# Order of the first gathers, weight fetches and score broadcast in the expert stage of a small language-model tower

### What is the reference?

```python
probs = softmax(x @ Wg + bg)                      # 8 experts
top_p = max(probs); expert = argmax(probs)        # one expert for each token
h = gelu(x @ W1[expert] + b1[expert])             # 192 -> 768
y = (h @ W2[expert] + b2[expert]) * top_p         # 768 -> 192
v = clip(y @ Wv + bv, -3, 3)
scores = sigmoid(x @ Wm + bm)
mask = scores >= top_k(scores, 204)[-1]           # in each batch row
gr, gi = diagonal_of_inverse(tridiagonal(v) - 1j) # in each batch row
feats = clip(stack([gr, gi]) * mask, -10, 10)
out = x_in + y + bk_scale * (feats @ Wo + bo)
```

### What was edited?

The order of three kinds of requests is altered. GpSimd issues the weights of slots 0 and 1, then waits for the row list, issues the gathers of slots 0 to 3, and then the weights of slots 2 and 3. SyncE requests the spread scores only once TensorE has done the first matmuls of two slots (`up_done` at 2). The filler matmuls that TensorE does between the row list and the first slot go from 50 to 24.

```diff
@@ block.sync
                 sp.wait_ge(s_out, 16)
+                sp.wait_ge(up_done, 2)
                 for b in range(B):
                     sp.dma_start(mem["score_all"][:, b, :], ...).then_inc(s_out, 16)
                 sp.dma_start(mem["score2"][:, :, :], ...).then_inc(s_out, 16)
@@ block.gpsimd
                 pool.wait_ge(table_ready, 1)
-                for s in range(DEEP):
+                for s in range(2):
                     weights(s)
                 pool.wait_ge(source_ready, 1)
                 for s in range(DEEP):
                     gather(s)
+                for s in range(2, DEEP):
+                    weights(s)
                 pool.wait_ge(index_ready, 1)
@@ block.tensor
                 pe.wait_ge(source_ready, 1)
-                keep_busy(50)
+                keep_busy(24)
                 pe.wait_ge(sT_ready, 1)
                 turn(0)
                 turn(1)
```

### What did one profiled run look like?

The page is one execution under the profiler, slowest core; times in us unless marked ns, Lnnn a source line. Parts: engine busy times, 40 slices in busy tenths (PEclk is TensorE's granted clock), DMA queues, the critical chain, the costliest instruction groups (busy, mean ns, idle before and its releaser), DMA issues. The chain is left out here.

```text
span 1189.6 us, 20845 instructions
## 1 busy us (share of the span) xinstructions
PE 1035.6 (87%) x7601; PEld 556.1 (47%) x7601; DVE 809.9 (68%) x2047; ACT 616.9 (52%) x956; POOL 361.8 (30%) x412
## 2 busy tenths in 40 slices
PE   2988989998989889988988889988996799999987
PEld 2775322333333333323322222326884788888843
DVE  3775777786787677767866797723336259888855
ACT  6111466477768676775866678883321133333301
POOL 5533023303431342125135100021102256555500
PEclk9876599799999999999999899998997899999989
DMA  6450013001220122013104100000226621223242
GB/s 149 105 120 25 1 50 98 29 24 40 61 86 15 51 86 61 5 50 99 51 19 123 39 1 2 2 1 29 71 76 201 260 83 46 84 84 119 92 121 106
DMA packets 61702, 82.21 MB, mean 69 GB/s; under 512 B 20234, under 2 KB 50047, under 8 KB 59879
## 3 DMA queue, kind: packets, MB, share of 16 engines
q1 hardware_dynamic: 46568, 55.42, 15.3%
q0 software_dynamic: 10896, 23.97, 7.2%
q10 hardware_dynamic: 4144, 1.58, 0.5%
HBM read 91.53 MB, written 26.53 MB: 99 GB/s over the span
## 5 line engine op out<-in xcount | busy, mean ns | idle before, releaser
L767 ACT ACTIVATE probs<-PSB 128x1024 f32<-128x1024 f32 x480 | 410.7, 901 | 155.9 <-PE PSB L732 153.9
L807 DVE TENSOR_REDUCE piece_max<-PSB 128x1 f32<-128x512 f32 (+3 forms) x720 | 376.9, 576 | 83.9 <-PE PSB L716 42.8
L712 PE MATMUL PSB<-KT,QT 48*128 48x512 f16 (+3 forms) x840 | 262.1, 366 | 60.0 <-DVE piece_max L807 26.4
L732 PE MATMUL PSB<-QT,KT 50*128 50x512 f16 x960 | 279.4, 363 | 10.5 <-ACT probs L767 9.4
L748 PE MATMUL PSB<-probs,VG 128*32 128x512 f32 (+3 forms) x1920 | 238.1, 569 | 0.0
L712 PEld LDWEIGHTS PSB<-KT,QT 48*128 48x128 f16 x840 | 69.4, 95 | 271.2 <-DVE piece_max L807 124.3
L682 POOL TENSOR_SCALAR_AFFINE_SELECT probs<-probs 128x512 f32<-128x512 f32 x96 | 60.9, 635 | 389.3 <-ACT probs L767 386.6
L1359 ACT ACTIVATE hidden<-PSB,expert_w 128x128 f32<-128x128 f32 x234 | 64.6, 375 | 165.0 <-PE PSB L1266 165.0
L804 DVE CUSTOM_DVE_ANT_0 above_first<-PSB,above_first 128x512 f32<-128x512 f32 x120 | 79.6, 688 | 62.8 <-ACT above_first L775 44.7
L732 PEld LDWEIGHTS PSB<-QT,KT 50*128 50x128 f16 x960 | 78.7, 95 | 60.6 <-ACT probs L767 49.1
L775 ACT ACTIVATE above_first<-PSB 128x512 f32<-128x512 f32 x120 | 67.5, 595 | 59.8 <-PE PSB L706 48.6
(11 more groups left out here) (287 smaller groups left out, 1441.9 us busy)
## 6 DMA issues: line engine op xcount, KB each, us to landing
rope<-in_rope SPq DMA_DIRECT2D x24, 512.0 KB, 3.4
parts<-rotated_split SPq DMA_DIRECT2D x48, 256.0 KB, 2.4
QT<-parts SPq DMA_DIRECT2D x144, 32.0 KB, 1.9
KT<-parts SPq DMA_DIRECT2D x144, 32.0 KB, 1.8
h_rows<-H SPq DMA_DIRECT2D x8, 384.0 KB, 3.4
x_rows<-VALL SPq DMA_DIRECT2D x8, 384.0 KB, 2.6
VALL<-h_rows SPq DMA_DIRECT2D x4, 768.0 KB, 8.2
out_h<-AO SPq DMA_DIRECT2D x6, 512.0 KB, 2.7
```

The source lines that it names most:

```text
L712: mm = pe.matmul(bank[:, 0:w], QT[at, r % 2, pr, q0:q0 + P], KT[at, r % 2, pr, k0:k0 + w], start=True, stop=kc != c)
L732: mm = pe.matmul(sbank(pr)[:, par, q0:CH], KT[at, r % 2, pr, j * P:(j + 1) * P], QT[at, r % 2, pr, c * CH + q0:(c + 1) * CH], start=True, ...
L767: act.activation(probs[:, step % NBUF, 2 * pr:2 * pr + 2, q0:CH], sbank(pr)[:, :, q0:CH], ACT.Exp, scale=1.0 / HD ** 0.5).then_inc(p_full, 1)
L807: dve.tensor_reduce(tops[:, h * CT + qt, kc:kc + 1], ring(item)[:, 0:piece_width(c, qt, kc)], AX.X, ALU.max).then_inc(ring_free, 1)
```

### What were the times without the change?

| | before |
|---|---|
| median of three runs | 1190.43 us |
| profiled execution, its own time | 1191.36 us |
| span of the profiled execution | 1189.6 us |
| mean granted TensorE clock | 0.928 |
| TensorE matmul busy | 1035.6 us (87%) |
| VectorE busy | 809.9 us (68%) |
| ScalarE busy | 616.9 us (52%) |
| GpSimd busy | 361.8 us (30%) |
| bytes moved by DMA | 82.21 MB |

### What was expected?

The prediction took a chain of dependent steps, with the second gather's late landing, to bound the kernel. It summed 6.5 + 1 - 0.5 = 7 us off 1190.4, giving 1183.4 us, range 1176 to 1191.

### What happened to the run time?

Faster: a run takes 0.6% less time than it did.

| | before | whole change | ratio, 95% interval |
|---|---|---|---|
| median, 20 runs of each | 1190.2 us | 1186.8 us | 0.994 [0.9912, 0.9967] |
| second set, 22 and 12 runs | 1185.69 us | 1188.42 us | 1.001 [0.9981, 1.004] |
| third set, 23 and 12 runs | 1187.1 us | 1183.45 us | 0.9997 [0.9965, 1.003] |
| profiled execution, its own time | 1191.36 us | 1172.89 us | |
| span of the profiled execution | 1189.6 us | 1171.1 us | |

The first ratio leaves out the runs that lie far above the fastest of their kernel (10 of the 20 after); by the medians of all runs it is 1186.8 / 1190.2 = 0.9971, or 3.4 us, and by their means 1184.7 / 1189.3, or 4.6 us.

What follows compares the result with a forecast made beforehand.

Steps and rivals of the forecast that it cites:

- the earlier start: At the first slot: second gather lands at 935.7, first matmuls near 936.2 instead of 942.69, 6.5 us earlier.
- The queue and the broadcast: At the second gather: four weight fetches ahead and the score broadcast on the wire make it land 10.14 us after issue.
- Plus 1 to 1.6 us if the clock holds: At the first slot's matmuls, 2.77 us for twelve at granted clock 0.81: a further 1 to 1.6 us, 1 us summed.
- worst case: Filler ends early, late weights starve slots 2 and 3, three slots at low clock: 4 us lost, 1194 us; slower 0.02.
- Cutting the filler gains nothing by itself: Before the first slot: going from 50 matmuls (5.63 us) to 24 only clears TensorE by 933.2, no gain itself.
- TensorE may wait 0 to 2 us for the weights of slots 2 and 3: At slots 2 and 3: weights issued after four gathers, landed by 948.5; wait 0 to 2 us, 0.5 us off the sum.
- The delay of the scores: At the score broadcast, asked for near 941: free, since the scores are first read at 974.14.
- one price for every execution: From row list to first slot: timings of one trace taken for every run, 7 us off 1190.4.

Runs made afterwards that it cites:

- second set: The whole change run again against the kernel before, on the same chip as the repeat of the new order alone: 1188.42 us against 1185.69, ratio 1.001.
- third set: The whole change run once more beside the kernel before, which was also timed against itself: 1183.45 us against 1187.1, ratio 0.9997.
- first trace: First profiled execution of the whole change (new order, held broadcast, 24 fillers) against the kernel before: 1172.89 us against 1191.36.

### Why the prediction of 1183.4 us was near, and where its steps failed

A slot is 128 token rows of one expert; the row list says which rows go to which slot, and the gathers that fetch the rows can start only when it is made. The main cause of what was measured: in the kernel before, the second slot's token rows wait for two things at once, the weight fetches of slots 2 and 3, which stand ahead in their own queue, and the 2 MB score broadcast in another queue of the same DMA engines. With both moved behind the gathers the second gather lands in 3.4 us instead of 10.1, and the first slot starts 5.4 us after the row list instead of 12.4. That 7.0 us was forecast as 6.5 and is still there at the sixth slot (29.9 us after the list against 37.5) and at the end of the span (252.3 against 259.3). The measured time fell by less, 3.4 us by the medians of the first 20 runs of each kernel and 4.6 us by their means, and by nothing measurable in two later sets of runs (ratios 1.001 and 0.9997, with intervals that hold 1). The traces make one reason plausible: most of the saving is there only in executions where the row list is made at full clock.

**Luck in the sum.** The forecast added 6.5 us for the earlier start and 1 us for the clock and took off 0.5 us for late weights, 7 us in all, and one pair of traces gives 7.0 us from the list to the end. The terms did not come out so: the start gained 7.0, the clock 0.2, and the wait moved to another slot. The start itself was near by two errors that nearly cancel: the landing of a gather is counted from the start of its issue (932.02 + 10.14 is the 942.16 us at which the transpose began), so the 0.96 us of issue that was added to 2.7 us is in it already, and the gather then took 3.38 us and not 2.7.

**The queue and the broadcast, right, but it takes both.** The prediction named the fetches ahead and the broadcast as what holds the second gather. With the broadcast held back and the four fetches left, the first slot started 9.8 us after the list; with the fetches moved and the broadcast left, 9.3; with neither changed 12.4; with both, 5.4 to 6.0. By the start of the sixth slot the single steps had won 1.8 and 3.3 us, and the two together 7.6 and 6.3 in the two traces with the list on time: more than their sum, since whichever was left kept the gathers waiting (the median of the first gathers' landing was 5.9 and 7.7 us, 2.6 or 2.7 with both gone, 9.7 with both there). Each single step has one such trace. The Trainium skill, "DMA: Bandwidth & Descriptors", section "Queues, rings and completion order", says that each DMA engine goes round between the queues it has work for, a packet from one and then from the next. The trace with only the fetches moved fits that: the second gather, whose issue began 0.59 us ahead of that of the broadcast in another queue, reached TensorE 7.1 us after its start, where with both gone the longest of the first gathers took 3.4 to 3.7 us.

**"Plus 1 to 1.6 us if the clock holds", missed.** The forecast put 1 us of this into its sum. The clock did not hold: TensorE idled 1.57 us for the second rows and the first slot's two halves took 2.38 and 1.65 us, against 2.77 and 1.45 before. From the first slot's start to the end of the second's `up` matmuls the change won 0.2 us. The forecast's worst case, three slots at the low clock at 3.5 us each, did not come: only the first slot ran low, and its `up` matmuls took 1.5 us more than the 1.58 and 0.94 us of full pace.

**"Cutting the filler gains nothing by itself", right by one trace each way.** The filler is the matmuls that TensorE does while it waits for the rows. Put back to 50 in the whole change, the first slot starts 1.7 us later but at full pace, and the second slot starts 9.53 us after the list against 9.33. Cut to 24 in the kernel before, the first slot starts 0.9 us later (13.3 us after the list against 12.4) and the third 0.2 us later.

**"TensorE may wait 0 to 2 us for the weights of slots 2 and 3", the wait was elsewhere.** Those weights were in time. Instead the rows of slot 4 (slots count from 0) came 1.22 us late: their gather was issued while the delayed broadcast and the weights of slots 2 and 3 kept the DMA engines busy (a share of 1.01), and it took 4.1 us to land. This came in all four traces that have the new order and the delayed broadcast, where slot 4 starts 5.0 to 6.4 us after slot 3, and in none of the other six (4.5). Slot 5 waits for its own weights in either kernel. In the first trace it took the delay up again (it waited 0.90 us, 2.22 before); in the other three the way from slot 3 to slot 5 is 0.5 to 0.9 us longer than the 11.8 of before. The delay of the scores was free, as forecast: VectorE first reads them 36.3 us after the list, 43.9 before.

**The step that failed: one price for every execution.** The forecast took the row list to come at the distance from the fetches that one trace showed, and 7 us off every run. In three of ten traces, one of the kernel before and two with the fetches moved, the list's 64 matmuls ran mostly at the low clock and took 12.0 us instead of 7.3. In the kernel before this costs almost nothing: fetches and broadcast go on meanwhile, so the gathers land in 6.7 us at most instead of 10.1, and the first slot starts 8.8 us after the late list instead of 12.4. It then runs at full clock, so that the second slot follows it by 2.4 us instead of 4.1. From the stage's opening to the last slot's result it is 235.6 us with a late list and 236.0 without. With the change the gathers hardly queue, so most of the delay stays: 234.8 us against 229.4 and 230.1. So the change is worth about 6 us (5.9 and 6.6) where the list is on time, and 0.8 us where it is late; taken at the sixth slot it is 6.3 and 7.6 us, and 2.0 us. Weighted three to seven, the first figures give an estimate of 4.6 us and the second of 5.5, from one or two traces of each kind.

The late list is no effect of the change: it came in both kernels, and in all ten traces the granted clock of the stage's first 2 us told it (1.00, which is 2.4 GHz, ahead of the three late lists, 0.50, which is 1.2 GHz, ahead of the seven others), over 20 us ahead of the first altered instruction. The Trainium skill, "TensorE: Matmul & The Clock Gate", Part 1 on the clock gate, says that the number of matmuls that run slow varies between runs of one kernel with the phase of the gate at the kernel's start. These traces agree in that the count varies: the same 64 matmuls of the same kernel took 7.34 us in one execution and 12.01 in another.

**What stays open.** How often the list is late in each set of runs is not known, since timed runs leave no trace; so the 1.001 of the second set and the 0.9997 of the third are not explained, only made plausible. With the fetches moved and the broadcast left early the kernel measured 1.0042 [1.0012, 1.0073], slower than before, while its trace reaches the sixth slot 3.3 us sooner after the list; why is not known. The kernel before, timed against itself, came out at 1.0004 [0.9972, 1.0035]: a change of 0.4% is at the edge of what such a set of runs can show.

### What carries over to other kernels?

When a small gather waits, list everything that the DMA engines move at that time, in its own queue and in others: taking away one of two blockers brought 1.8 or 3.3 us by the sixth slot, taking both 6.3 to 7.6. Where one branch (here the row list) sometimes runs late, work out the saving for the late case too, since a queue that drains meanwhile hides the delay and a change that shortens the queue has little left to win (0.8 to 2.0 us here). Where the stages ahead of a change vary by more than it is worth, measure from a landmark just ahead of it, and look whether the clock was the same.

### What did the runs show that was not expected?

The stage's opening lay anywhere from 890.8 to 907.4 us in ten traces, over twice what the change saves at best. Inside the stage one instruction group has two durations, 7.34 and 12.0 us, by whether the clock was already low at the opening. And gathers that land in 2.5 to 3.7 us when the DMA engines are mostly free took up to 8.7 beside 2 MB asked for in another queue 0.59 us after the issue of the second of them began.
